# Cutting the interleaved projection matmuls of an attention kernel into other pieces

**Profiler page.** The page is one execution under the profiler, slowest core; times in us unless marked ns, Lnnn a source line. Parts: engine busy times, 40 slices in busy tenths (PEclk is TensorE's granted clock), DMA queues, the critical chain, the costliest instruction groups (busy, mean ns, idle before and its releaser), DMA issues. The chain is left out here.

```text
span 2095.7 us, 26660 instructions; the slowest of 8 cores (2078.0 to 2095.7 us)
## 1 busy us (share of the span) xinstructions
PE 1453.0 (69%) x8552; PEld 510.2 (24%) x8552; DVE 634.5 (30%) x870; ACT 1276.2 (61%) x1254; POOL 26.1 (1%) x35
## 2 busy tenths in 40 slices
PE   1544798689779967985887689779966674455343
PEld 0221232123223322331232223223312221122111
DVE  3664222222221222223122222222231010445555
ACT  1432677677678767875876687678757885022122
POOL 0000000000000000000000000000000000000000
PEclk9776799899999989999999999999989988666555
DMA  6330000000100010001001000100000002302202
GB/s 101 118 102 30 1 6 7 5 1 6 11 1 6 1 11 1 6 1 11 1 6 11 1 1 6 11 1 6 1 0 1 1 1 62 69 1 80 65 16 80
DMA packets 44596, 44.34 MB, mean 21 GB/s; under 512 B 34993, under 2 KB 35122, under 8 KB 44466
## 3 DMA queue, kind: packets, MB, share of 16 engines
q1 hardware_dynamic: 16162, 33.72, 5.2%
q0 software_dynamic: 28304, 8.92, 4.2%
HBM read 43.16 MB, written 8.39 MB: 25 GB/s over the span
## 5 line engine op out<-in xcount | busy, mean ns | idle before, releaser
L847 ACT ACTIVATE PT_sb<-score_ps,negB_sb 128x1024 bf16<-128x1024 f32 x1024 | 1141.5, 1115 | 380.4 <-PE score_ps L763 302.6
L761 PE MATMUL score_ps<-qT_sb,kT_sb 64*128 64x512 bf16 x1024 | 403.1, 400 | 209.7 <-ACT PT_sb L847 112.6
L777 PE MATMUL pv_ps<-PT_sb,v_sb 128*64 128x512 bf16 x1024 | 415.0, 405 | 14.2 <-ACT PT_sb L847 10.1
L781 PE MATMUL pv_ps<-PT_sb,v_sb 128*64 128x512 bf16 x1024 | 415.9, 406 | 0.0
L763 PE MATMUL score_ps<-qT_sb,kT_sb 64*128 64x512 bf16 x1024 | 407.5, 404 | 0.0
L787 PE MATMUL z_ps<-PT_sb,onesb_sb 128*64 128x512 bf16 x1024 | 402.8, 393 | 0.0
L784 PE MATMUL z_ps<-PT_sb,onesb_sb 128*64 128x512 bf16 x1024 | 402.7, 393 | 0.0
L616 PE MATMUL qkv_ps<-xhq_sb,wq_sb 128*128 128x512 bf16 x1120 | 291.3, 386 | 15.2 <-DVE kT_sb L631 15.2
L761 PEld LDWEIGHTS score_ps<-qT_sb,kT_sb 64*128 64x128 bf16 x1024 | 93.9, 93 | 596.2 <-issue 594.1
L802 DVE RECIPROCAL zb_sb<-z_ps 128x512 f32<-128x512 f32 x32 | 107.5, 3358 | 221.3 <-PE z_ps L787 181.6
L777 PEld LDWEIGHTS pv_ps<-PT_sb,v_sb 128*64 128x64 bf16 x1024 | 113.5, 111 | 201.9 <-issue 153.6
(11 more groups left out here) (81 smaller groups left out, 804.8 us busy)
## 6 DMA issues: line engine op xcount, KB each, us to landing
xtile_sb<-x SPq DMA_DIRECT2D x32, 512.0 KB, 4.2
xres_sb<-x SPq DMA_DIRECT2D x16, 512.0 KB, 8.6
out<-u_sb SPq DMA_DIRECT2D x16, 512.0 KB, 3.7
wq_sb<-wqkv POOLq DMA_DIRECT2D x24, 256.0 KB, 4.8
wout_sb<-wout POOLq DMA_DIRECT2D x1, 2048.0 KB, 22.4
win_sb<-win POOLq DMA_DIRECT2D x1, 128.0 KB, 22.6
rw_sb<-rw POOLq DMA_DIRECT2D x1, 128.0 KB, 22.5
w2b_sb<-w2b POOLq DMA_DIRECT2D x1, 128.0 KB, 22.8
```

The costliest lines, as they stand in the source:

```text
L761: e.matmul(o, w, r, start=True, stop=True))
L777: a=s0, b=s1: e.matmul(o, w, r, start=a, stop=b, skip_group_check=True))
L781: e.matmul(o, w, r, start=a, stop=b, skip_group_check=True))
L847: e.activation(out=o, in_=i_, func=AF.Exp, bias=b, scale=0.125))
```

**Timings so far.**

- time, median of 2 runs: 2093.72 us (2093.34 to 2094.09)
- profiled execution, its own time: 2097.22 us
- its span, slowest core: 2095.7 us (cores 2078.0 to 2095.7)
- PE busy: 1453.0 us, 69%
- ACT busy: 1276.2 us, 61%
- DVE busy: 634.5 us, 30%
- exponentials, L847: 1024 of 1115 ns, 1141.5 us
- idle of ACT before them: 380.4 us, 302.6 of it until a score matmul, L763
- mean granted clock of this core: 0.872

**Task.**

```python
def attn(x, ln_gamma, ln_beta, w_qkv, b_qkv, w_out, b_out):     # x: 4 x 4096 x 1024
    h = layernorm(x) * ln_gamma + ln_beta
    qkv = h @ w_qkv + b_qkv                                       # 16 heads of 64
    scores = einsum('bhqd,bhkd->bhqk', q, k) / sqrt(64)
    out = einsum('bhqk,bhkd->bhqd', softmax(scores), v)
    return x + (out @ w_out + b_out)
x = layernorm(x + attn(x, ...))
x = layernorm(x + ffn(x, ...))     # small: 1024 -> 64 -> 1024 -> 64 -> 1024
```

**Change tried.** The generator yields twice inside each group of 8 projection matmuls (before the 4th and the 7th) and not once (before the 5th), and `finish_qt` calls it three times and not four.

```diff
@@ qkv_steps_gen
             for kc in range(8):
-                if kc == 4:
+                if kc in (3, 6):
                     yield (m, n, "mid")
@@ finish_qt
         if gen is not None:
             next(gen, None)
             next(gen, None)
             next(gen, None)
-            next(gen, None)
```

**After the run.** The edit cost 3.9% of the run time.

| | before | after |
|---|---|---|
| time, median | 2094.34 us (10 runs) | 2177.13 us (11 runs) |
| ratio | | 1.0386, 95% interval 1.0356 to 1.0415 |
| span of the profiled execution, slowest core | 2095.7 us | 2175.6 us |
| mean granted clock of that core | 0.872 | 0.842 |
| ACT idle before the exponentials | 380.4 us | 218.7 us |

What follows compares the result with a forecast made beforehand. ScalarE's exponentials were taken to pace the attention loop. Per subgroup border 32 us added less 17 removed, net 15 to 16, seven times about 110, plus some us for TensorE's clock: 2207 us, 2160 to 2245 8 times in 10.

Steps and rivals of the forecast that it cites:

- Counting pieces against calls: Generator in a subgroup: 93 pieces for 76 calls, so 17 left over, the last q unit and the whole bound chain.
- the steady rate of 1.20 us an exponential: Attention loop: twelve exponentials take 14.39 us with or without projection matmuls between, so cutting bursts finer removes little.
- Added at each border, 32 us: Seven subgroup borders: leftover q unit, reciprocal and bound run alone, 34 us, of which 32 new.
- Removed in the loop, 17 us: Per subgroup: waits that vanish once the bound leaves the loop, plus shorter work at borders, 17 us.
- 13 us of waits in the bound's pieces: Inside the loop: the bound's 23 exponentials take 40.6 us where 27.6 would do, 13 us removed.
- 3 of the wait before them: Before the bound's exponentials: a wait of 7.64 us instead of 4.48 at another border, 3 us removed.
- perhaps 1 us more: At the borders, which lose a matmul burst: perhaps 1 us removed.
- 15 to 16 were forecast: Net loss in us at each of seven subgroup borders, about 110 us in all.
- The missing call: Subgroup ends: 3 calls instead of 4 at each of four, 76 instead of 80; borders lose a burst, perhaps 1 us.
- The clock: TensorE, idle in the bound chain, should come back at a lower clock and cost some us more, as an estimate.
- The way to the other side: Bound chain at 6 us a third, other borders' stalls 3 us less each: near 2085 us; within 2% had chance 0.09.

**Why the prediction came out right, and what in it was off.**

The main cause: the generator needs a call for each piece, and the change makes 93 pieces out of 73 and gives them 76 calls in place of 80. So 17 pieces, the last q unit and the whole norm bound of the next subgroup, run behind each subgroup with ScalarE idle. From a subgroup's last exponential to the next one's first it now takes 38.0 us and took 3.0, at seven borders. Two runs show it. With the change whole but five more calls in every query tile, so that nothing is left over, that border was 3.0 us again and the kernel took 2099.5 us. (That this is the time of the kernel before is a coincidence: fewer calls at the tile ends gain, and the finer pieces with their added calls cost as much.) And with nothing but the bound put behind the subgroup, in a kernel that has the old cuts and the three calls and takes 2023.8 us with the bound in its loop, the border was 35.1 us and the time 2162.6 us.

**Counting pieces against calls: right.** It gave which work is left over, and that all of the next subgroup's exponentials wait for it. The cut itself is nearly free in the loop, as forecast from the steady rate of 1.20 us an exponential: the changed kernel's tiles 2 and 3, which hold projection pieces alone, take 41.0 and 42.2 us, and with the old cuts and the same three calls they take 40.8 and 44.4. What is not free is to fit the extra pieces in: with the five more calls these tiles took 43.6 and 46.9 us, and that kernel took 76 us more than the one with the old cuts and three calls, in which nothing is left over either.

**Added at each border, 32 us: 35.0 measured.** The forecast was the time to the reciprocal, then reciprocal, multiply, evacuation and the bound. The three thirds of the bound take 8.6 us each, where 8.9 had been read from the first bound. What was undersized is the way to the reciprocal: 1.2 us after the last exponential was assumed, and it started 3.5 us after it, behind another q unit's evacuation. With no q unit at the border it started 1.5 us after it, and the border took 35.1 us instead of 38.0.

**Removed in the loop, 17 us: 23 measured, after 1.3 of cost in tile 1.** Forecast were 13 us of waits in the bound's pieces, 3 of the wait before them, and "perhaps 1 us more" at the borders, which lose a burst of matmuls. The bound's pieces gave back 11.8 us: from the third exponential of the fourth tile to its 26th it takes 29.2 us and took 41.0. The first two steps of that tile gave back 6.5 us and not 3: they take 5.4 us and took 11.9. Tiles 2 and 3 gave back 5.5 us together, 5.0 of them in their first two steps. So the term that was mis-sized is the wait at the start of the tiles, 4 us forecast and 11.5 measured. In tile 4 the wait of 7.64 us had been compared with one of 4.48 at another tile, but another wait stood just before it. ACT's timeline at the start of a fourth tile, before:

```profile
1143.83 1.11 ACT L847 ACTIVATE PT_sb<-score_ps,negB_sb 128x1024 bf16<-128x1024 f32 x1 [2.02 <-PE score_ps L763]
```

and after, where this is the only long wait of the tile's first two steps:

```profile
1185.97 4.73 ACT L846 ACTIVATE PT_sb<-score_ps,negB_sb 128x1024 bf16<-128x1024 f32 x4 [3.02 <-PE score_ps L763]
```

Net the changed kernel loses 11.5 us a subgroup (with 0.3 gained in the steps between tiles) where 15 to 16 were forecast, and so 83 us and not 113. It is partly luck that the forecast is not further off: 3 us too little were added and some 7 too little removed, and the two errors partly cancel.

**Where the 19.0 us of the fourth tile came from.** TensorE takes its instructions in order here, and the bound waited inside its own piece for VectorE's reduction, so that score matmuls queued behind that wait: 86.3 us in 62 waits in the kernel before. With that wait alone moved to just before the next bound matmul, these waits vanish, the fourth tile takes 49.4 us where it took 60.8, and the kernel takes 2015.0 us, 0.958 of before. The second part is a collision: the bound's first piece fell right behind the end of a tile, where its square stands on VectorE behind a reciprocal of 3.36 us, and ScalarE waited 7.64 us. With the bound begun three calls later and nothing else changed, the longest wait there is 2.73 us and the kernel takes 2062.9 us, 31 less than before. The Trainium skill, Trainium Architecture — The Big Picture, section Inside one NeuronCore, says that each engine has its own instruction stream and that the engines meet only at semaphores; by that rule a wait placed early in one stream stops all that stands behind it, and the traces agree: 86.3 us of such waits before, none of score matmuls for a reduction once the wait was moved.

**The missing call was judged too small.** It was counted as a call lost and 1 us gained. Taken alone it moves the bound off the reciprocal and shortens the burst of matmuls at the tiles' ends, and the kernel takes 2023.8 us, 73 us less than the kernel before. About half of that comes with the later start of the bound; the rest lies mostly in tiles 2 and 3, which it shortens by 2.0 and 1.5 us, and no run isolates it. Within the change most of that is not to be had, because no bound piece is left in the loop: with the finer cut alone the kernel took 2188.2 us, so the missing call is worth about 11 us beside it. The two halves do not add: minus 73 and plus 91 would be plus 18, and together they are plus 83.

**The clock: right in kind, small.** TensorE was to come back at a lower clock. In the 9 us after a border in which it had little to do the granted clock is 0.59 of full speed in the mean: at 0.50, the lower of its two levels (1.2 and 2.4 GHz), until some 6 us after the first exponential, then at the upper. Tile 1 takes 1.3 us more, 9 us in all. It takes 1.2 us more with the old cuts too, when the bound alone stands behind the subgroup, so the cost belongs to the border and not to the cut; that it is the clock is likely but was not tested by itself. The Trainium skill, TensorE: Matmul & The Clock Gate, section Part 1: The HAM clock gate, says that an idle array is held at half its rate and that activity releases it. The trace agrees: 1.00 before the border, 0.62 in it, 1.00 from 1062 us on.

**The way to the other side did not come.** The prediction's strongest case for no loss was a bound that runs at 6 us a third behind the subgroup. A third of the bound took 8.6 us when it ran free of the score matmuls, not 6: it is a chain of matmul, reduction and maximum, each waiting for the last.

Open: why the missing call shortens tiles 2 and 3, how the 1.3 us of tile 1 divide, and what the kernel would take with the reduction's wait moved and the bound begun later at once.

**What to carry to other kernels.**

When background work is fed into a loop in pieces, count pieces against calls before looking at the size of a piece: what is left over runs with nothing beside it, and a chain of small dependent steps is a costly thing to leave. More calls are no free cure: where they fall decides what they cost. Then look at where each waiting piece falls: a wait belongs just before the instruction that needs it, and a piece that needs another engine should not fall where that engine has a long instruction of its own, here the reciprocal at the end of a tile. A fall of the idle time before the main instruction is no gain by itself; look for the small instruction that now waits in its place.

**What the runs showed of the hardware.**

The same bound matmul of 512 columns has a duration of 0.58 us in the border and 0.39 in the loop. PE's timeline of after, in the border, at a granted clock of 0.51, the lower level:

```profile
1027.34 0.58 PE L694 MATMUL qkv_ps<-xh_tile,onesb_sb 128*128 128x512 bf16 x1 [4.67 <-DVE xh_tile L686]
```

The time of a bound step barely shows it. In the border it is 1.86 us from one reduction's start to the next, of which the reduction and the maximum are busy 0.69 and 0.16. In the loop of the kernel before, at a granted clock of 1.00, a bound matmul starts at 1171.16 and the score matmul that waits for its reduction and maximum starts 1.77 us later:

```profile
1172.93 0.37 PE L761 MATMUL score_ps<-qT_sb,kT_sb 64*128 64x512 bf16 x1 [1.38 <-DVE nmax_sb L711]
```

Not expected was that one position in the loop costs twice the other: the same bound piece held ScalarE up 0.98 us at an even key step and 1.97 us at an odd one, where it follows the eight PV and sum matmuls of two steps as well as the score matmuls.
